# First scores of a half ahead of the last down product, turn and queries one step later, and the copies and first up product re-ordered with them

## The chip, the core and the metric

The kernel runs on one core of a Trainium2 chip. The metric is the device time of one execution in microseconds. All times below are microseconds on the clock of the profiled execution unless marked ns. The engines are TensorE (PE; its weight loads are shown as PEld), VectorE (DVE), ScalarE (ACT), GpSimd (POOL) and SyncE (SP), which issues the DMAs. Each engine runs its own instruction queue in order, and semaphores tie the queues together.

## The reference

The model is a tokenizer, one linear-attention block, one mixture of experts, then eight transformer layers and a second mixture of experts. The change lies in the eight layers, for 2 images of 288 tokens (3 tiles of 96) and 192 channels, in fp32:

```python
for l in range(8):
    out = out + msa(layernorm(out, ln1_g[l], ln1_b[l]), ...)   # 12 heads of 16
    h = layernorm(out, ln2_g[l], ln2_b[l])
    h = gelu(h @ w1[l].T + b1[l], approximate=False)            # 192 -> 768
    out = out + (h @ w2[l].T + b2[l])                           # 768 -> 192
```

In `msa` every head has its own 16x16 query, key and value weights; the scores are softmaxed over 288 keys. The kernel takes the exact row maximum of the scores out of them before the exp.

## The kernel before

The eight layers are written once as a list of steps (`half`, `body`, `begin`, `end`), and each engine runs that list with its own class: a step that has nothing for an engine is empty there. The order of calls in `half` is therefore the order of every engine's queue. The layers span about 281 to 915 of the profiled execution; the loop body (two halves) runs seven times, with an opening half before and a closing half behind it.

A **half** does the attention of one image `b` in layer `n` together with the rest of the layer of the other image `o = 1 - b`. It has two stages.

*Rows stage*, 18 units `u`. `row` (L1680 on) makes a score tile of two heads on TensorE (2 matmuls, L1689), and VectorE takes its row maximum (L1962). Beside the rows, TensorE does for image `o`: the last weighing of its attention (`weigh`, step 8) and the copy `collect` and `turn_back`/`merge` of its last four heads (u = 0 and 1), the second norm (`norm`, `apply`), at u = 4 the turn of the MLP's input (`turn`, transposes L1653, written out to `xT` by ScalarE in two chunks of channels, L1800), then from u = 6 six `up` products (L714) with ScalarE's gelu (L1840), and from u = 13 six `down` products (L1773), each second one followed by VectorE's add to the residual R (L1987). Five of the six down products lie beside rows; the last comes behind `shift` (L1700: the maxima turned to a row, copied by ScalarE, L1820, and stored into the stack by a DMA, L1595).

*Attention stage*, 9 steps `k` of four heads' scores for one key tile. `scores(k)` is two pairs of matmuls (L1716), `exps(k)` is one exp by ScalarE for each pair (L1833), `weigh(k)` is four matmuls on 32-column strips, shown as x8 (L1730). On TensorE step k issues: scores k+1, a turn back (L1737, k = 3 and 6), query products, weigh k, a turn. A pair of scores waits for the exp of the pair two before it; weigh k waits for both exps of step k. Every third step closes a quad of heads: VectorE copies it to `oT` (`collect`, L1967), TensorE turns it back, and VectorE divides and adds it to R (`merge`, L1972 to L1976).

Beside the steps, the next layer of image `o` is prepared: VectorE's and GpSimd's `norm`, `apply` at k = 0 (xn, L1929), at k = QUERY_AT - 2 the `turn` of xn and VectorE's write of `pT` (L1937), at QUERY_AT `input_parts` (the high part by ScalarE, L1810, the low part by VectorE, L1948), at QUERY_AT and QUERY_AT + 1 two `query` products each (L1666), and one step behind them `split` (high part ScalarE L1815, low part VectorE L1955) and `stack`: three DMAs for each half of the heads (L1590). The next half's row 0 waits for the first three, its row 9 for the other three. In the halves that prepare image 0, ScalarE and VectorE also make `weight_parts` at k = 0.

PSUM: rows and scores use banks 0 to 3, weighing 4 and 5, the turns, queries, values, up and down share banks 6 and 7.

Of the kernel before, what the change touches and what calls it, by code (L numbers as in the profile page):

```python
# [20 lines left out]
ACT = mybir.ActivationFunctionType  # L21
# [6 lines left out]
NT = 3  # L28
TILES = B * NT
TOK = NT * TILE  # L30
# [25 lines left out]
QUADS = 3  # L56
# [21 lines left out]
def build(nc, a, out):  # L78
    ctx = ExitStack()

    def sb(name, shape, dt=F32):
        return ctx.enter_context(nc.sbuf_tensor(name, shape, dt))
# [4 lines left out]
    with ctx:  # L87
        bank = ctx.enter_context(nc.psum_tensor("bank", [128, 8, 512], F32))
# [15 lines left out]
        xT = sb("xT", [128, 2, B, TOK])  # L104
# [122 lines left out]
        w1 = sb("w1", [128, 2, MLP])  # L227
# [433 lines left out]
        def rb(name, shape, dt=F32):  # L661
            return layer_tensors.enter_context(nc.sbuf_tensor(name, shape, dt))
# [7 lines left out]
        oT = rb("oT", [128, 2, TOK])  # L670
# [40 lines left out]
        def two_chunks(out_ap, lhs, rhs):  # L711

            for c in range(2):
                last = nc.tensor.matmul(out_ap, lhs(c), rhs(c), start=(c == 0), stop=(c == 1))  # L714
            return last
# [204 lines left out]
        def pair(name):  # L920
            return [sem(f"{name}{b}") for b in range(B)]
# [421 lines left out]
        xT_up = pair("xT_up")  # L1343
# [14 lines left out]
        pv_done = pair("pv_done")  # L1358
        o_copied = pair("o_copied")
        o_turned = pair("o_turned")  # L1360
        o_added = pair("o_added")
        up_done1 = pair("up_done1")
# [9 lines left out]
        STEPS = QUADS * NT  # L1372
        UNITS = 2 * STEPS

        MERGE_AT, APPLY_AT, UP_AT, FIRST_SHIFT, DOWN_AT = 1, 3, 6, 12, 13
        QUERY_AT = 3
        DOWNS = 2 * NT
        SIDE = 6
        WARM = 10
# [56 lines left out]
        def half(s, b, n, mlp_of, project_of, closing=False):  # L1436

            o = 1 - b
            for u in range(ROWS):
                if u == 0 and mlp_of is not None:
                    s.row_free(o, mlp_of)
                s.row(b, n, u)
                if u == FIRST_SHIFT:
                    s.shift(b, n, 0)
                    if closing:
                        for k in range(4):
                            s.first_high(k)  # L1450
                if mlp_of is None:
                    s.fill(1)
                if mlp_of is not None:
                    if u == 0:
                        s.weigh(o, mlp_of, STEPS - 1)
                        s.collect(o, mlp_of, QUADS - 1)
                    if u == MERGE_AT:
                        s.turn_back(o, mlp_of, QUADS - 1)
                        s.merge(o, mlp_of, QUADS - 1)
                        s.norm(o, mlp_of, 1)  # L1460
                    if u == APPLY_AT:
                        s.warm(b, n)
                        s.apply(o, mlp_of, 1)
                if u == APPLY_AT:
                    for j in range(NT):
                        s.values(b, n, j)
                if mlp_of is not None:
                    if u == APPLY_AT + 1:
                        s.side_free(b, n)
                        s.turn(o, mlp_of, 1)  # L1470
                    if UP_AT <= u < UP_AT + MLPC:
                        s.up(o, mlp_of, u - UP_AT)
                    if DOWN_AT <= u < DOWN_AT + DOWNS:
                        s.down(o, mlp_of, u - DOWN_AT)
            s.shift(b, n, 1)
            if mlp_of is not None:
                for k in range(ROWS - DOWN_AT, DOWNS):
                    s.down(o, mlp_of, k)
            if project_of is not None:
                s.norm(o, project_of, 0)  # L1480
            s.scores(b, n, 0)
            for k in range(STEPS):
                if k + 1 < STEPS:
                    s.scores(b, n, k + 1)
                s.exps(b, n, k)
                if k >= NT and k % NT == 0:
                    s.turn_back(b, n, k // NT - 1)
                if project_of is not None:
                    if k == 0:
                        s.apply(o, project_of, 0)  # L1490
                        if o == 0:
                            s.weight_parts(project_of)
                    if k in (QUERY_AT + 1, QUERY_AT + 2):
                        c = k - QUERY_AT - 1
                        for u in (2 * c, 2 * c + 1):
                            s.split(o, project_of, u)
                        s.stack(o, project_of, c)
                    if k == QUERY_AT:
                        s.input_parts(o, project_of)
                    if k in (QUERY_AT, QUERY_AT + 1):  # L1500
                        for u in (2 * (k - QUERY_AT), 2 * (k - QUERY_AT) + 1):
                            s.query(o, project_of, u)
                if closing:
                    if k == 0:
                        s.close_norm(o)
                    if k == 2:
                        s.close_apply(o)
                    if k == 4:
                        s.close_parts(o)
                    if k >= 5:  # L1510
                        s.first_weights(k - 5)
                if k < STEPS - 1:
                    s.weigh(b, n, k)
                if project_of is not None and k == QUERY_AT - 2:
                    s.turn(o, project_of, 0)
                if closing and k == 3:
                    s.close_turn(o)
                if k >= NT and k % NT == 0:
                    s.merge(b, n, k // NT - 1)
                if k % NT == NT - 1 and k < STEPS - 1:  # L1520
                    s.collect(b, n, k // NT)

        def begin(s):
# [119 lines left out]
        def layers_tensor(pe):  # L1643
            class Tensor(Steps):
# [111 lines left out]
                def up(self, b, n, m):  # L1756
                    if m == 0:
                        pe.wait_ge(w1_in, n * 32 + 32)
                        pe.wait_ge(xT_up[b], 2 * n + 2)
                    if m >= 2:  # L1760
                        pe.wait_ge(gelu_ready[b], n * MLPC + m - 1)
                    two_chunks(bank[:, SIDE + m % 2, 0:TOK], lambda c: w1[:, c, m * 128:(m + 1) * 128],
                               lambda c: xT[:, c, b, :]).then_inc(up_done1[b], 1)

                def down(self, b, n, k, closing=False):
                    j, second = divmod(k, 2)
# [14 lines left out]
            s = Tensor()  # L1781
# [6 lines left out]
        def layers_scalar(act):  # L1788
            class Scalar(Steps):
# [38 lines left out]
                def exps(self, b, n, k):  # L1828
                    for u in (2 * k, 2 * k + 1):
                        act.wait_ge(scores_done[b], n * UNITS + u + 1)  # L1830
                        if u >= 4:
                            act.wait_ge(pv_done[b], n * STEPS + (u - 4) // 2 + 1)
                        nc.scalar.activation(probs[0:TILE, u % 4, :, :], bank[0:TILE, 2 * (u % 2):2 * (u % 2) + 2, 0:TOK], ACT.Exp,  # L1833
                                             scale=float(DH) ** -0.5).then_inc(probs_ready[b], 1)

                def up(self, b, n, m):
                    if m == 0:
                        act.wait_ge(l_mvec_in, n * 32 + 32)
                    act.wait_ge(up_done1[b], n * MLPC + m + 1)
                    nc.scalar.activation(hidT[:, m, :], bank[:, SIDE + m % 2, 0:TOK], ACT.Gelu,  # L1840
                                         bias=m_cols[:, M_B1 + m:M_B1 + m + 1]).then_inc(gelu_ready[b], 1)
                    if m == MLPC - 1:
                        nc.scalar.activation(table_carrier[:, :], eps5[0:1, 0:1], ACT.Exp)
# [16 lines left out]
            s = Scalar()  # L1860
# [40 lines left out]
        def layers_vector(dve):  # L1901
            class Vector(Steps):
# [60 lines left out]
                                            AX.X, ALU.max, negate=True).then_inc(row_taken[b], 1)  # L1963

                def collect(self, b, n, o):
                    dve.wait_ge(pv_done[b], n * STEPS + (o + 1) * NT)
                    nc.vector.tensor_copy(oT[:, o % 2, :], bank[:, 4 + o % 2, 0:TOK]).then_inc(o_copied[b], 1)  # L1967

# [60 lines left out]
            s = Vector()  # L2029
# [66 lines left out]
        while at < B * TOK:  # L2096
            n = min(TILE - at % TILE, 128 - at % 128)
# [597 lines left out]
        @block.scalar  # L2695
        def _(act):
            tokenizer_scalar(act)
            attn_scalar(act)
            mix_scalar(act)
            layers_scalar(act)  # L2700
            mix2_scalar(act)
# [84 lines left out]
```

## Time and profile before

| what | us |
|---|---|
| timed runs, median of 3 | 1092.85 |
| timed runs, lowest and highest | 1086.31 and 1099.14 |
| profiled execution | 1074.25 |
| its span, first to last instruction | 1072.3 |
| TensorE busy | 1016.4 |
| VectorE busy | 699.5 |
| ScalarE busy | 557.8 |
| one half in the loop, s_0 to the next s_0 | 39.0 |

The TensorE clock granted over the whole execution is 0.985 of full speed, and 1.00 in the layers. A matmul's end is modelled, so the starts are the more exact numbers. "Idle before" is the time in which the engine had nothing running ahead of an instruction, with what released it.

### The profile page before, as it was taken

To read this page: it belongs to the slowest core of one execution; us is meant where nothing else is said; L and a number is where in the kernel's file an instruction comes from. 1 tells how busy PE (TensorE), PEld (TensorE's weight loads), DVE (VectorE), ACT (ScalarE), POOL (GpSimd) and SP (SyncE) were. 2 spreads that over 40 slices of the span, in tenths; PEclk is the share of its full clock that TensorE was granted. 3 is DMA by queue.
4 is the path that set the end of the run, shared out by engine and by line. 5 is a ranking of instruction groups with operands and counts; after the bars stand their busy time and mean duration, and the time that the engine had idled before them with its cause. 6 is when DMAs were issued, how large, how long until landed. Compare 5 with 4: busy or idle time off the path is not lost.

```text
span 1072.3 us, 19736 instructions
## 1 busy us (share of the span) xinstructions
PE 1016.4 (95%) x7123; PEld 794.0 (74%) x7123; DVE 699.5 (65%) x1688; ACT 557.8 (52%) x1016; POOL 81.2 (8%) x144
## 2 busy tenths in 40 slices
PE   6999999999899999999999999999999998999998
PEld 3778679999757756766766766766775775899997
DVE  0866647766866666666666666666676665586874
ACT  0543425663266466456455555556546555766562
POOL 1011010000010010100100100001001001000000
PEclk9999958999999999999999999999999999999999
DMA  9300012221221041032032041031031020432200
GB/s 353 104 2 1 1 30 82 88 87 43 62 59 34 19 106 50 1 105 50 1 105 50 1 105 50 1 105 50 7 99 50 26 71 2 136 100 69 75 1 17
DMA packets 36079, 64.19 MB, mean 60 GB/s; under 512 B 7128, under 2 KB 22016, under 8 KB 35264
## 3 DMA queue, kind: packets, MB, share of 16 engines
q1 hardware_dynamic: 36032, 63.55, 20.7%
q8 instruction: 31, 0.51, 0.2%
q14 instruction: 16, 0.13, 0.0%
HBM read 41.19 MB, written 0.44 MB: 39 GB/s over the span
## 4 chain that ended last, share of the span: by engine, by line
PE 81%; DVE 10%; ACT 5%; issue 2%; DMA 1%; POOL 0%; SPq 0%; ACTq 0%; DVEq 0%
PE bank L714 12%; PE bank L968 11%; PE bank L1716 10%; PE bank L1773 9%; PE bank L1730 8%; PE bank L1689 5%; PE bank L1035 4%; PE bank L2300 3%; DVE minus_max L1962 3%; PE bank L1666 3%; PE bank L1653 2%; PE bank L328 2%; PE bank L2301 1%; PE bank L1737 1%; ACT xT L1800 1%
## 5 line engine op out<-in xcount | busy, mean ns | idle before, releaser
L1962 DVE TENSOR_REDUCE minus_max<-bank 96x2 fp32r<-96x576 f32 x288 | 211.1, 749 | 89.2 <-PE bank L1689 88.0
L1833 ACT ACTIVATE probs<-bank 96x576 f32<-96x576 f32 x288 | 170.4, 643 | 54.8 <-PE bank L1716 51.6
L1689 PE MATMUL bank<-qk_stack 127*96 127x288 f32 x576 | 158.5, 360 | 3.8 <-DMA qk_stack<-qk_parts 1.5
L1716 PE MATMUL bank<-qk_stack 128*96 128x288 f32 x576 | 123.4, 322 | 9.5 <-ACT probs L1833 7.9
L1716 PEld LDWEIGHTS bank<-qk_stack 128*96 128x96 f32 x576 | 73.4, 161 | 72.1 <-ACT probs L1833 64.5
L714 PE MATMUL bank<-xT,w 128*128 128x288 f32 x384 | 109.5, 409 | 5.9 <-ACT xT L1800 5.9
L1689 PEld LDWEIGHTS bank<-qk_stack 127*96 127x96 f32 x576 | 83.5, 163 | 41.4 <-issue 14.8
L1773 PE MATMUL bank<-w,hidT 128*96 128x192 f32 x576 | 110.1, 328 | 0.2 <-ACT hidT L1840 0.2
L1730 PE MATMUL bank<-probs,v_ext 128*32 128x288 f32 x1152 | 99.7, 418 | 0.4 <-ACT probs L1833 0.4
L1773 PEld LDWEIGHTS bank<-w,hidT 128*96 128x96 f32 x576 | 89.2, 163 | 3.2 <-issue 2.1
L1840 ACT ACTIVATE hidT<-bank,m_cols 128x288 f32<-128x288 f32 x96 | 48.0, 500 | 79.6 <-PE bank L714 79.6
L714 PEld LDWEIGHTS bank<-xT,w 128*128 128x128 f32 x384 | 67.1, 189 | 20.6 <-issue 5.8
L968 PE MATMUL bank<-xA_parts,gate_up_parts 128*128 128x288 f32 x288 | 55.9, 303 | 0.8 <-ACT mid L2401 0.8
L1820 ACT ACTIVATE shift_rows<-bank 6x288 fp32r<-6x288 f32 x32 | 12.5, 391 | 77.5 <-PE bank L1700 77.5
L2415 ACT ACTIVATE mid<-bank,b_cols 128x576 f32<-128x576 f32 (+1 forms) x49 | 31.9, 665 | 40.2 <-PE bank L968 40.0
L2477 DVE TENSOR_TENSOR hid_low<-mid,hid_high 128x576 fp32r<-128x576 f32 (+1 forms) x61 | 37.0, 628 | 21.6 <-ACT hid_high L2395 21.2
L1824 ACT ACTIVATE v_ext<-bank 96x192 f32<-96x192 f32 x48 | 15.7, 326 | 67.3 <-PE bank L1677 67.1
L1955 DVE SCALAR_TENSOR_TENSOR qk_parts<-bank,p_cols,qk_parts 96x288 fp32r<-96x288 f32 x64 | 30.0, 509 | 26.0 <-ACT qk_parts L1815 25.3
L1880 POOL TENSOR_TENSOR veps<-mv,eps 128x3 f32<-128x3 f32 x31 | 6.0, 195 | 539.3 <-DVE mv L1923 539.3
L968 PEld LDWEIGHTS bank<-xA_parts,gate_up_parts 128*128 128x128 f32 x288 | 45.0, 195 | 1.0 <-ACT mid L2401 1.0
L1987 DVE TENSOR_TENSOR R<-R,bank 96x192 f32<-96x192 f32 x48 | 16.8, 351 | 41.2 <-PE bank L1773 41.2
L1730 PEld LDWEIGHTS bank<-probs,v_ext 128*32 128x32 f32 x1152 | 22.6, 108 | 28.1 <-issue 18.5
(345 smaller groups left out, 1919.0 us busy)
## 6 DMA issues: line engine op xcount, KB each, us to landing
qk_stack<-qk_parts SPq DMA_DIRECT2D x96, 216.0 KB, 3.6
w<-in_w SPq DMA_DIRECT2D x12, 576.0 KB, 5.0
w<-in_w_a SPq DMA_DIRECT2D x12, 384.0 KB, 4.5
patches<-in_patches SPq DMA_DIRECT2D x4, 1024.0 KB, 10.0
gate_up_w<-in_gate_up_a SPq DMA_DIRECT2D x8, 384.0 KB, 3.3
gate_up_w<-in_gate_up_b SPq DMA_DIRECT2D x16, 192.0 KB, 3.8
w<-in_w_b SPq DMA_DIRECT2D x16, 192.0 KB, 4.6
down_w<-in_down SPq DMA_DIRECT2D x8, 288.0 KB, 3.1
```

Of the source, the lines that this page charges most:

```text
L714: last = nc.tensor.matmul(out_ap, lhs(c), rhs(c), start=(c == 0), stop=(c == 1))
L968: last = nc.tensor.matmul(out_ap, w, x, start=(k == 0), stop=(k == len(passes) - 1))
L1035: last = nc.tensor.matmul(bank[0:TILE, 6 + i % 2, 0:D], hid_of(e)[:, x * F1C + c, b, tokens], down_of(e)[:, w, c, :], start=(c == 0 and x ...
L1666: last = nc.tensor.matmul(bank[0:HALF, SIDE + which, 0:TOK], qk_w_parts[:, w, c, which * HALF:(which + 1) * HALF], pT_parts[:, x, c, :], s ...
L1689: last = nc.tensor.matmul(bank[0:TILE, 2 * (u % 2) + r, 0:TOK], qk_stack[0:SHIFT_ROW, b, 2 * g + r, 0, j * TILE:(j + 1) * TILE], qk_stack[ ...
L1716: last = nc.tensor.matmul(bank[0:TILE, 2 * (u % 2) + r, 0:TOK], qk_stack[:, b, 2 * g + r, 1, t * TILE:(t + 1) * TILE], qk_stack[:, b, 2 * ...
L1730: last = nc.tensor.matmul(bank[32 * r:32 * r + 32, 4 + quad % 2, 0:TOK], v_ext[:, b * NT + t, 4 * quad + r, :], probs[:, (2 * k + r // 2) ...
L1773: last = nc.tensor.matmul(bank[0:TILE, SIDE + j % 2, 0:D], hidT[:, c, j * TILE:(j + 1) * TILE], w2[:, c, :], start=(c == 0), stop=(c == ML ...
L1833: nc.scalar.activation(probs[0:TILE, u % 4, :, :], bank[0:TILE, 2 * (u % 2):2 * (u % 2) + 2, 0:TOK], ACT.Exp, scale=float(DH) ** -0.5).the ...
L1840: nc.scalar.activation(hidT[:, m, :], bank[:, SIDE + m % 2, 0:TOK], ACT.Gelu, bias=m_cols[:, M_B1 + m:M_B1 + m + 1]).then_inc(gelu_ready[b ...
L1962: nc.vector.tensor_reduce(minus_max[:, j, 2 * g:2 * g + 2], bank[0:TILE, 2 * (u % 2):2 * (u % 2) + 2, 0:TOK], AX.X, ALU.max, negate=True). ...
L2477: nc.vector.tensor_tensor(hid2_low[:, m, b, :], mid2[:, m, b, :], hid2_high[:, m, b, :].bitcast(F32), ALU.subtract).then_inc(hid2_lo, 1)
```

## The change

`scores(b, n, 0)` moves ahead of the down products that are left over behind the rows (one of them) and of the next layer's norm. QUERY_AT goes from 3 to 4: the turn of the input, its parts, the queries, the splits and the stack's DMAs come one step later each. The first quad's `collect` stands ahead of the turn instead of behind it. The last quad's `collect` is done by ScalarE instead of VectorE. The first up product waits for one chunk of its input at a time.

```diff
--- before.py
+++ after.py
@@ -1373,7 +1373,7 @@
         UNITS = 2 * STEPS
 
         MERGE_AT, APPLY_AT, UP_AT, FIRST_SHIFT, DOWN_AT = 1, 3, 6, 12, 13
-        QUERY_AT = 3
+        QUERY_AT = 4
         DOWNS = 2 * NT
         SIDE = 6
         WARM = 10
@@ -1473,12 +1473,12 @@
                     if DOWN_AT <= u < DOWN_AT + DOWNS:
                         s.down(o, mlp_of, u - DOWN_AT)
             s.shift(b, n, 1)
+            s.scores(b, n, 0)
             if mlp_of is not None:
                 for k in range(ROWS - DOWN_AT, DOWNS):
                     s.down(o, mlp_of, k)
             if project_of is not None:
                 s.norm(o, project_of, 0)
-            s.scores(b, n, 0)
             for k in range(STEPS):
                 if k + 1 < STEPS:
                     s.scores(b, n, k + 1)
@@ -1511,13 +1511,15 @@
                         s.first_weights(k - 5)
                 if k < STEPS - 1:
                     s.weigh(b, n, k)
+                if k == NT - 1:
+                    s.collect(b, n, 0)
                 if project_of is not None and k == QUERY_AT - 2:
                     s.turn(o, project_of, 0)
                 if closing and k == 3:
                     s.close_turn(o)
                 if k >= NT and k % NT == 0:
                     s.merge(b, n, k // NT - 1)
-                if k % NT == NT - 1 and k < STEPS - 1:
+                if k % NT == NT - 1 and NT <= k < STEPS - 1:
                     s.collect(b, n, k // NT)
 
         def begin(s):
@@ -1756,11 +1758,14 @@
                 def up(self, b, n, m):
                     if m == 0:
                         pe.wait_ge(w1_in, n * 32 + 32)
-                        pe.wait_ge(xT_up[b], 2 * n + 2)
                     if m >= 2:
                         pe.wait_ge(gelu_ready[b], n * MLPC + m - 1)
-                    two_chunks(bank[:, SIDE + m % 2, 0:TOK], lambda c: w1[:, c, m * 128:(m + 1) * 128],
-                               lambda c: xT[:, c, b, :]).then_inc(up_done1[b], 1)
+                    for c in range(2):
+                        if m == 0:
+                            pe.wait_ge(xT_up[b], 2 * n + c + 1)
+                        last = nc.tensor.matmul(bank[:, SIDE + m % 2, 0:TOK], w1[:, c, m * 128:(m + 1) * 128], xT[:, c, b, :],
+                                                start=(c == 0), stop=(c == 1))
+                    last.then_inc(up_done1[b], 1)
 
                 def down(self, b, n, k, closing=False):
                     j, second = divmod(k, 2)
@@ -1833,6 +1838,12 @@
                         nc.scalar.activation(probs[0:TILE, u % 4, :, :], bank[0:TILE, 2 * (u % 2):2 * (u % 2) + 2, 0:TOK], ACT.Exp,
                                              scale=float(DH) ** -0.5).then_inc(probs_ready[b], 1)
 
+                def collect(self, b, n, o):
+                    if o < QUADS - 1:
+                        return
+                    act.wait_ge(pv_done[b], n * STEPS + STEPS)
+                    nc.scalar.activation(oT[:, o % 2, :], bank[:, 4 + o % 2, 0:TOK], ACT.Copy).then_inc(o_copied[b], 1)
+
                 def up(self, b, n, m):
                     if m == 0:
                         act.wait_ge(l_mvec_in, n * 32 + 32)
@@ -1963,6 +1974,8 @@
                                             AX.X, ALU.max, negate=True).then_inc(row_taken[b], 1)
 
                 def collect(self, b, n, o):
+                    if o == QUADS - 1:
+                        return
                     dve.wait_ge(pv_done[b], n * STEPS + (o + 1) * NT)
                     nc.vector.tensor_copy(oT[:, o % 2, :], bank[:, 4 + o % 2, 0:TOK]).then_inc(o_copied[b], 1)
```

## Rows read from the trace of the kernel before

**Rows 1.** The page's chain of waits, shares of the span by engine.
```profile
PE 81%; DVE 10%; ACT 5%; issue 2%; DMA 1%; POOL 0%; SPq 0%; ACTq 0%; DVEq 0%
```

**Rows 2.** Waits of TensorE: waiter <- released by: us in total, times, longest.
```profile
PE bank L714 <- ACT xT L1800: 5.9, 16, 0.4
```

**Rows 3.** Timeline at a boundary: start, us, engine line op, tiles xcount [idle before <-releaser].
```profile
568.98 1.18 PE L1773 MATMUL bank<-w,hidT 128*96 128x192 f32 x6
569.18 0.40 ACT L1820 ACTIVATE shift_rows<-bank 6x288 fp32r<-6x288 f32 x1 [4.64 <-PE bank L1700]
...
569.86 0.82 PE L1716 MATMUL bank<-qk_stack 128*96 128x288 f32 x4
570.20 0.35 DVE L1987 TENSOR_TENSOR R<-R,bank 96x192 f32<-96x192 f32 x1 [1.41 <-PE bank L1773]
570.46 1.19 ACT L1833 ACTIVATE probs<-bank 96x576 f32<-96x576 f32 x2 [0.88 <-PE bank L1716]
...
571.16 0.24 PEld L1716 LDWEIGHTS bank<-qk_stack 128*96 128x96 f32 x2 [0.73 <-ACT probs L1833]
...
571.70 0.24 PEld L1716 LDWEIGHTS bank<-qk_stack 128*96 128x96 f32 x2 [0.30 <-ACT probs L1833]
...
573.05 0.96 DVE L1929 TENSOR_SCALAR xn<-R,mv,rstd 96x192 f32<-96x192 f32 x3 [1.24 <-POOL rstd L1882]
...
574.24 0.70 PE L1653 MATMUL bank<-ident,xn 96*96 96x96 f32 x6
...
574.72 0.74 PE L1716 MATMUL bank<-qk_stack 128*96 128x288 f32 x4
```

**Rows 4.** Timeline of TensorE's weight loads: a second pair in step 3.
```profile
576.55 0.24 PEld L1716 LDWEIGHTS bank<-qk_stack 128*96 128x96 f32 x2 [0.29 <-ACT probs L1833]
```

**Rows 5.** Timeline from the queries to the next half's first rows.
```profile
576.39 0.77 ACT L1810 ACTIVATE pT_parts<-pT 96x288 fp32r<-96x288 f32 x2
...
576.86 0.82 DVE L1948 TENSOR_TENSOR pT_parts<-pT,pT_parts 96x288 fp32r<-96x288 f32 x2 [0.25 <-ACT pT_parts L1810]
...
577.37 0.77 PEld L1666 LDWEIGHTS bank<-pT_parts,qk_w_parts 128*96 128x96 f32 x6 [0.24 <-DVE pT_parts L1948]
...
583.27 0.49 PE L1737 MATMUL bank<-ident,oT 128*96 128x128 f32 x3
...
583.69 0.69 PE L1730 MATMUL bank<-probs,v_ext 128*32 128x288 f32 x8
583.79 0.23 DVE L1972 RECIPROCAL o_rec<-bank 96x12 f32<-96x12 f32 x1 [0.82 <-PE bank L1737]
...
584.31 0.77 PE L1716 MATMUL bank<-qk_stack 128*96 128x288 f32 x4
...
585.01 0.69 PE L1730 MATMUL bank<-probs,v_ext 128*32 128x288 f32 x8
...
585.72 0.49 PE L1689 MATMUL bank<-qk_stack 127*96 127x288 f32 x2
...
586.93 0.46 DVE L1967 COPY oT<-bank 128x288 f32<-128x288 f32 x1
```

**Rows 6.** Timeline of TensorE alone, the half before that one.
```profile
530.82 0.82 PE L1716 MATMUL bank<-qk_stack 128*96 128x288 f32 x4
...
546.51 0.49 PE L1689 MATMUL bank<-qk_stack 127*96 127x288 f32 x2
```

**Rows 7.** One line, the stack's transfers (L1590) of the first group: duration ns, landing.
```profile
L1590 SPq DMA_DIRECT2D qk_stack<-qk_parts x3: 610/617/637, 579.0 to 580.4; - x3
...
DMA to landing us min/median/max: 2.9/3.3/3.6
```

**Rows 8.** Timelines of the MLP stage, of a half and of the next.
```profile
560.03 0.75 DVE L1962 TENSOR_REDUCE minus_max<-bank 96x2 fp32r<-96x576 f32 x1 [0.48 <-PE bank L1689]
...
592.93 1.07 ACT L1800 ACTIVATE xT<-bank,m_cols 128x288 f32<-128x288 f32 x2 [0.18 <-PE bank L1653]
...
594.14 0.72 PE L714 MATMUL bank<-xT,w 128*128 128x288 f32 x2 [0.44 <-ACT xT L1800]
```

## What the change will do to the time

> **What bounds the kernel now.** I read first the page's chain of waits: TensorE carries 81% of the chain that ended last [rows 1]. So the question is what lets TensorE's in-order queue issue earlier. Then the waits by engine pair: one wait of TensorE recurs 16 times, once per MLP, 5.9 us in all, for the turned MLP input [rows 2]. Then the timeline of one half, first scores to next first scores, about 39 us. I call s_k and w_k the scores and the weighing of step k, q01 and q23 the query products, tb0 and tb1 the turns back. The profiled execution took 1074.25 us; the three timed runs have a median of 1092.85. The sum is made against the profiled one, and the saving is taken off the median unscaled.
>
> At the boundary the last down product issues at 568.98 and s_0 0.88 later, at 569.86; its exps start 0.60 on; s_1 can only start at 571.16 and its second pair at 571.70, each about 0.06 after an exp has ended [rows 3]. TensorE waits there with nothing to issue. Two more kinds of wait lie in the steps: a scores step's second pair stands 0.24 behind its first and waits for an exp on top, 0.18 in s_2, 0.29 in s_4 and in s_7, 0.30 in s_1; s_4's is shown [rows 4]. Without a wait it is 0.70 from scores to weighing and 0.62 from there to the next scores [rows 5].
>
> **Scores ahead of the last down product.** Nothing is removed; three matmuls (0.88 of issue) change places with s_0. New, on the old clock: s_0 at 568.98. ScalarE's shift copy ends at 569.58 [rows 3], so the exps start at 569.59 and 570.13 and end at 570.23 and 570.78. The down product fills 569.46 to 570.34; s_1 starts at 570.34 instead of 571.16, a gain of 0.82, its second pair at 570.83. The wait isn't shortened, it is filled.
>
> What becomes late is the next layer's input. The residual add moves from 570.20 to 570.68 (+0.48), and behind it the norm, GpSimd's part included: xn at 573.53 to 574.49 instead of 573.05 to 574.01. Today's turn issues at 574.24, when TensorE gets there [rows 3]; it would now get there at about 573.4 and wait 0.6 to 1.1 us, all later scores behind it. Alone, this edit gives its gain back. The next edit keeps it.
>
> **Turn and queries a step later.** No instruction is added. w_0 is at 571.26, s_2 at 571.89 (its second pair waits 0.19 for an exp), w_1 at 572.75, s_3 at 573.38 without the turn ahead of it (second pair 573.74, waits 0.12), w_2 at 574.17, the turn at 574.79, after the last xn: no wait. The turn takes 0.48 of issue [rows 3], so s_4 is at 575.27 and tb0 at 575.87. The first heads' copy stands ahead of the turned input on VectorE; it ends at about 575.4, as the turned product arrives, so it delays neither that nor tb0. Were the turn 0.5 later in its place, that cover would be gone and the copy would stay free: only pT would be late.
>
> Here a new wait opens. Past w_3 (576.35) and s_5 (576.98) TensorE is ready for q01 at 577.58. The input's high parts (ScalarE) stand behind step 4's exps: 576.96. The low parts (VectorE) follow 0.47 later, 577.43; the first merge now stands ahead of them, starts 0.52 after tb0 and is through at 577.4, just in time. q01 issues 0.51 after the low parts start [rows 5]: 577.94, a wait of 0.36 where there is next to none today. The splits of q23 now fall between the exps of steps 6 and 7: q23 issues at about 580.1, ScalarE splits 581.2 to 582.1, and s_7, which the next exps need, issues at 581.6: they could start at 582.25 in any case. The second merge moves to about 584.1, ahead of the next half's first row maximum.
>
> From s_1 to the next half's row 0 the same instructions issue in another order: 14.56 us today, of which 0.30 + 0.18 + 0.29 + 0.29 = 1.06 are waits, so 13.50 of issue [rows 3 to 5]. New waits: 0.25 in s_1, 0.19, 0.12, 0.36: 0.92. Row 0 at 570.34 + 14.42 = 584.76 instead of 585.72: a gain of 0.96 in this kind of half, where ScalarE and VectorE also make the weight parts. The other kind takes 15.69 from s_0 to row 0 today against 15.86 here [rows 5, 6], so 0.79 there. Seven halves of each: 12.3 us. The closing half has no queries but the same first scores: 0.8. The opening half has no down product to swap and some 0.2 of the query wait: -0.2.
>
> **The stack's transfers.** SP issues the next half's stack about 1.65 after q01 starts; the three parts go out from 579.0 to 580.4 and land within 2.9, 3.3 and 3.6 us, the last at 584.0, 1.7 ahead of row 0 [rows 5, 7]. New: first at 579.6, third at 580.95, landed at 584.55; row 0 wants it at 584.76. Margin 0.2: priced at nothing, with 0 and 0.3 per half (4.5 us) as the two ends. The Trainium skill (DMA: Bandwidth & Descriptors, Anatomy of one DMA) gives about 2.0 us plus bytes over 436 GB/s, for 216 KB an estimate of 2.5 us, which would leave 1.3 of margin; the trace shows 2.9 to 3.6 for parts issued back to back, and decides. What else SP issues stands behind the stack and has no waiter near.
>
> **Up's first product on half its input.** Both chunks of up 0 wait for both xT writes today: these run from 592.93 to 594.00, about 0.5 apart, and TensorE starts at 594.14 [rows 8]. New: the first is there at 593.5, but TensorE is at row 6 to 593.70 (0.44 of idle stand before 594.14); the second chunk issues at 594.14, as its half lands, 0.38 earlier than now. By the same steps 0.31 in the other kind. Behind it TensorE issues without a gap while VectorE idles before each row maximum [rows 8], so it lasts: 16 x 0.345 = 5.5 us, in accord with 5.9 [rows 2].
>
> **Last heads' copy on ScalarE.** The nearest row is ScalarE's copy of 288 columns from PSUM, 0.40; VectorE's takes 0.46 [rows 3, 5]. VectorE's next work, row 1's maximum, has to wait for its product to 587.3 in either order, and the merge stands behind that: priced at 0. Were it as slow as ScalarE's slower kind here (1.07 for two [rows 8]) it would cost 0.13 each, 2 us. The Trainium skill (ScalarE: Activation LUTs, Rules for kernel authors) prefers VectorE for simple arithmetic, up to about 3 times faster per element in bf16, which speaks against the move; this trace's fp32 copies show no such thing.
>
> **Sum:** 12.3 + 0.8 - 0.2 + 5.5 = 18.4 us. Profiled 1055.9; on the median 1092.85 - 18.4 = 1074.5 us, 1.7% less.
>
> **Rivals.**
> *Row 0 waits for its stack.* For: margin 0.2, and a late q01 makes the stack late too, with w_8 queued behind row 0. Against: today it is 1.7 early. At 0.3 to 0.6 per half 4.5 to 9 us go back: about 1081.
> *ScalarE's loop takes it back.* If second pairs wait longer than my 0.12 to 0.25 where tb0 and q01 no longer give slack, 0.4 more per half: 6 us, 1080. For: exps release most scores. Against: the heavy step is split in two.
> *No query wait.* 14 x 0.36 = 5 us more: 1069.
> *Nothing.* The turn waits for xn after all (0.6 to 1.1 per half, as above), and only up's gain is left: 1087.
> *Slower.* The stack lands late. A half gains about 0.88 + 0.35 = 1.23; from a last landing 0.2 + 1.23 = 1.4 later than mine it loses, at 2.2 later 12 us: 1105. For: landings grow with what is queued (2.9 to 3.6). Against: q23's parts go out over a microsecond after the first three.
>
> **How the numbers follow.** Forecast 0.50; row 0 waits 0.18; ScalarE's loop 0.12; no query wait 0.08; nothing 0.08; slower 0.04. About 1% (10.9 us) is what a measurement of this kernel can tell from no change. Faster by more: 0.50 + 0.09 + 0.10 + 0.08 = 0.77. Within: the rest of the second and third, and nothing, 0.19. Slower: 0.04. The range holds the ends of the stack, the loop and the query wait, and the spread of the timed runs (6 us either way): 1064 to 1087.
>
> **What would show it.** Right: s_1 right behind the down product; no wait of the turn on xn; a wait of q01 for pT_parts of 0.3 to 0.4; half periods of 37.9 instead of 39.1; the wait for xT between up 0's two chunks. Wrong: row 0 waiting for the stack's DMA, a turn that waits for xn, second pairs that wait over 0.4.

## The result, and the profile after

The changed kernel takes 1042.44 us (median of 4 runs, 1040.68 to 1056.35); the kernel before 1089.58 beside it (4 runs, 1081.86 to 1099.14). The ratio is 0.9585, with a 95% interval of 0.9501 to 0.9668. I had said 1074.5, and at best 1064: the change is more than twice as good as forecast. But the two profiled executions differ by less, 1074.25 against 1044.07, 30.2 us. Executions of one kernel differ by how long TensorE runs at half clock in them, and the experiments are about that. The two spans and the granted clock by slice, first the page of before, then of after (the clock's digits are tenths of full speed, one for each 40th of the span):

```profile
span 1072.3 us, 19736 instructions
...
PEclk9999958999999999999999999999999999999999
```

```profile
span 1042.0 us, 19743 instructions
...
PEclk9999989999999999999999999999999999999999
```

Both have a slice or two at low clock early on, ahead of any line that the change touches; before lost more there. Where 30.2 us went can be read off two marks, the first and the last shift product (L1700 before, L1702 after):

| stretch | before | after | difference |
|---|---|---|---|
| start to first shift product | 291.0 | 280.8 | 10.2, ahead of the change |
| first to last shift product (15 halves) | 592.2 | 573.1 | 19.1 |
| last shift product to the end | 189.1 | 188.1 | 1.0 |

So the layers gained 19.1 us and the closing 1.0, where the prediction had 18.4 in all. The other 10.2 lie ahead of every edited line. The boundary in the changed kernel, start, duration, engine, line, tiles, and idle time with its releaser:

```profile
588.58 0.29 PE L1702 MATMUL bank<-ident_r,minus_max 96*6 96x96 f32 x3
588.81 0.73 PE L1718 MATMUL bank<-qk_stack 128*96 128x288 f32 x4
588.91 0.40 ACT L1825 ACTIVATE shift_rows<-bank 6x288 fp32r<-6x288 f32 x1 [4.78 <-PE bank L1702]
589.32 1.18 ACT L1838 ACTIVATE probs<-bank 96x576 f32<-96x576 f32 x2
...
589.38 1.14 PE L1778 MATMUL bank<-w,hidT 128*96 128x192 f32 x6
590.22 0.84 PE L1718 MATMUL bank<-qk_stack 128*96 128x288 f32 x4
590.56 0.35 DVE L2000 TENSOR_TENSOR R<-R,bank 96x192 f32<-96x192 f32 x1 [2.11 <-PE bank L1778]
...
593.42 0.96 DVE L1940 TENSOR_SCALAR xn<-R,mv,rstd 96x192 f32<-96x192 f32 x3 [1.25 <-POOL rstd L1893]
...
594.52 0.70 PE L1655 MATMUL bank<-ident,xn 96*96 96x96 f32 x6
594.66 0.46 DVE L1980 COPY oT<-bank 128x288 f32<-128x288 f32 x1 [0.28 <-PE bank L1732]
```

This answers [rows 3]: the down product stands between s_0 and s_1, s_1 follows it at once, the first copy runs under the turn, and the turn stands 0.62 behind w_2 (593.90), so it waits for nothing. Then the queries, as in [rows 5]:

```profile
596.68 0.77 ACT L1815 ACTIVATE pT_parts<-pT 96x288 fp32r<-96x288 f32 x2
596.87 0.35 DVE L1989 TENSOR_TENSOR R<-R,o_tmp 96x192 f32<-96x192 f32 x1
597.16 0.82 DVE L1959 TENSOR_TENSOR pT_parts<-pT,pT_parts 96x288 fp32r<-96x288 f32 x2
...
597.67 1.02 PE L1668 MATMUL bank<-pT_parts,qk_w_parts 128*96 128x288 f32 x6 [0.26 <-DVE pT_parts L1959]
...
604.49 0.50 PE L1691 MATMUL bank<-qk_stack 127*96 127x288 f32 x2
```

The low parts start as the merge ends, q01 waits for them, and the next half's row 0 is at 604.49, 15.68 behind s_0 (the prediction: 15.78). TensorE's waits over the run answer [rows 2] (total, times, longest):

```profile
PE bank L1655 <- DVE xn L1940: 9.0, 16, 1.3
...
PE bank L1668 <- DVE pT_parts L1959: 4.1, 16, 0.3
PE bank L1691 <- DMA qk_stack<-qk_parts: 2.0, 2, 1.5
```

The wait for xT, 5.9 us before, is gone; one for pT_parts has come; the stack is waited for twice, 1.5 us in the opening half as before and 0.5 once more.

**What I read on.** The start-to-start time of the halves, taken at ScalarE's second shift copy of each, is 39.05 and 39.47 in turn in the kernel before and 37.83 and 37.93 after; the longer ones are the halves in which the weight parts are made. Two copies of before (the one ahead of them is at 569.18, [rows 3]), then two of after (behind the 588.91 above):

```profile
608.66 0.40 ACT L1820 ACTIVATE shift_rows<-bank 6x288 fp32r<-6x288 f32 x1 [4.78 <-PE bank L1700]
...
647.71 0.40 ACT L1820 ACTIVATE shift_rows<-bank 6x288 fp32r<-6x288 f32 x1 [4.64 <-PE bank L1700]
```

```profile
626.74 0.40 ACT L1825 ACTIVATE shift_rows<-bank 6x288 fp32r<-6x288 f32 x1 [4.64 <-PE bank L1702]
...
664.67 0.40 ACT L1825 ACTIVATE shift_rows<-bank 6x288 fp32r<-6x288 f32 x1 [4.78 <-PE bank L1702]
```

In a second profile of the unchanged kernel before (first experiment) some halves were 1.7 longer. That is what the rest of this document is about.

### The profile page after: what moved, and what is told of

Same layout as the page of the kernel before. It is cut to its first block, busy times and chain, and to the rows that moved or that the text cites. A ratio compares the mean times of both kernels' runs of the same rounds, so it can differ in the third digit from the quotient of the medians.

```text
span 1042.0 us, 19743 instructions
## 1 busy us (share of the span) xinstructions
PE 996.8 (96%) x7123; PEld 786.9 (76%) x7123; DVE 689.5 (66%) x1672; ACT 563.7 (54%) x1032; POOL 82.1 (8%) x144
## 4 chain that ended last, share of the span: by engine, by line
PE 79%; DVE 12%; issue 3%; ACT 3%; DMA 1%; POOL 0%; SPq 0%; ACTq 0%; DVEq 0%
PE bank L968 11%; PE bank L1766 9%; PE bank L1778 9%; PE bank L1718 7%; PE bank L1732 7%; PE bank L1691 7%; PE bank L1035 4%; PE bank L2313 3%; DVE minus_max L1973 3%; PE bank L1668 3%; PE bank L1655 2%; PE bank L714 2%; PE bank L328 2%; PE bank L2314 1%; DVE stats L1930 1%
## 5 line engine op out<-in xcount | busy, mean ns | idle before, releaser
L1718 PE MATMUL bank<-qk_stack 128*96 128x288 f32 x576 | 115.7, 319 | 0.8 <-ACT probs L1838 0.8
L1940 DVE TENSOR_SCALAR xn<-R,mv,rstd 96x192 f32<-96x192 f32 x93 | 29.6, 372 | 19.9 <-POOL rstd L1893 19.9
```

The costliest lines, as they stand in the source:

```text
L1718: last = nc.tensor.matmul(bank[0:TILE, 2 * (u % 2) + r, 0:TOK], qk_stack[:, b, 2 * g + r, 1, t * TILE:(t + 1) * TILE], qk_stack[:, b, 2 * ...
```

## Experiments

Kernels that were timed together share a chip and the runs of the kernel before. First a table of all, then the reading. A half "loses clock" where it is 1.7 us longer than the others of its kind; "early stretch" says whether the profile shows TensorE at half speed from 136.5 to 138 on until 165 to 168 us.

| kernel | halves of the two kinds, no clock lost | halves that lose clock, of 15 | early stretch | timed runs |
|---|---|---|---|---|
| before, first profile | 39.05, 39.47 | 0 | yes | 1060.3 to 1099.8 (all runs) |
| ctl_before | 39.05, 39.48 | 8 | yes | 1060.4, 1085.2, 1086.8, 1096.1 |
| scores_only | 39.35, 39.49 | 2 | no | 1064.1 to 1070.8 |
| query_only | 39.14, 39.40 | 2 | yes | 1077.0 to 1090.5 |
| scores_query | 38.26, 38.41 | 4 | no | 1052.5 to 1070.0 |
| copy_only | 39.04, 39.46 | 2 | yes | 1060.9, 1076.8, 1080.1, 1080.2 |
| after, first profile | 37.83, 37.93 | 0 | no; 7 us, from 150 to 157 | 1040.7 to 1056.4 |
| long_wait | none (40.8, 41.2 with the loss) | 15 | yes | 1087.9 to 1102.6 |
| up_only | 38.65, 38.99 | 0 | no | 1053.2, 1053.8, 1054.8, 1067.2 |
| pad_up | 39.06, 39.47 | 0 | yes | 1060.7, 1072.1 to 1076.5 |
| ctl_after, after_again | 37.83, 37.93 | 0, 0 | yes, no | 1040.8 to 1041.5 (5), 1051.1 to 1054.9 (5) |
| q01_behind | 37.86, 37.94 | 0 | yes | 1040.9, 1041.0, 1052.1 to 1056.1 |
| pad_early (twice) | 37.82, 37.93 | 0, 0 | no, no | 1042.0 to 1044.1 (12) |
| before_pads | 39.05, 39.49 | 0 | no | 1061.5 to 1062.3 |

### The two kernels again

No edit. 

> The kernel before, unchanged, under a new label. Two theories on the 10.2 us that its profiled execution lost ahead of the layers (first shift product L1700 at 291.0 against L1702 at 280.8 in the changed kernel, with the TensorE clock at half speed from 138 to 167 against 152 to 156): A, the half-speed stretch comes and goes between executions of one kernel: here the first L1700 lies somewhere between 280 and 291, and the timed spans spread with it. B, it belongs to the program: the first L1700 is at 291 again, and every timed span is near 1072. In both the layers, first to last L1700, take 592 us.

> The changed kernel, unchanged, under a new label. First to last L1702 573 us in both theories. A: the first L1702 lies anywhere between 280 and 291, and one execution in a few is some 10 us longer. B: it is at 281 again.

Neither theory had the layers right for ctl_before: first to last shift product took 605.6 us, 13.4 more than in the first profile, by the same instructions. Eight halves were 1.7 longer. The first shift product was at 288.5. Granted clock is the column behind POOL's (then DMA share and GB/s); ctl_before, one half that loses clock and one that doesn't:

```profile
435.00:440.00 5.00, 3.98 (x18) 2.49 (x17) 3.33 (x7) 2.56 (x5) 1.66 (x2) 0.82 0.00 0
440.00:445.00 5.00, 5.00 (x22) 3.98 (x22) 2.46 (x4) 1.97 (x4) 0.00 (x0) 0.84 0.00 0
...
475.00:480.00 5.00, 4.09 (x22) 2.67 (x23) 4.30 (x9) 3.21 (x6) 2.46 (x3) 1.00 0.17 47
480.00:485.00 5.00, 5.00 (x26) 4.03 (x25) 3.02 (x4) 2.04 (x5) 0.00 (x0) 1.00 0.00 0
```

And where in the half, the timeline of TensorE:

```profile
435.81 0.87 PE L1653 MATMUL bank<-ident,xn 96*128 96x96 f32 x6 [0.56 <-DVE xn L1929]
436.46 1.00 PE L1689 MATMUL bank<-qk_stack 127*96 127x288 f32 x4
437.91 2.02 PE L714 MATMUL bank<-xT,w 128*128 128x288 f32 x4 [0.44 <-ACT xT L1800]
439.32 1.09 PE L1689 MATMUL bank<-qk_stack 127*96 127x288 f32 x2
440.21 1.81 PE L714 MATMUL bank<-xT,w 128*128 128x288 f32 x4
441.64 0.64 PE L1689 MATMUL bank<-qk_stack 127*96 127x288 f32 x2
```

TensorE waits 0.56 for xn, works 1.7, waits 0.44 for xT, and then runs up 0, row 7 and most of up 1 at half speed, 1.2 instead of 2.4 GHz: up 0 to row 7 is 1.41 instead of 0.83. By the two windows above (0.82 and 0.84) it was at half speed for 1.8 us ahead of 440 and 1.6 behind it, 3.4 in all, which costs 1.7; it is back at 441.6. The Trainium skill (TensorE: Matmul & The Clock Gate, Part 1) says that the gate is set by how busy TensorE has been and lists these two levels, and the rows agree; the single gaps here are 0.56 us and less, so it is not one long gap that does it.

ctl_after lost clock only ahead of the layers (first shift product at 291.4); its halves took 573.2 us, against 573.1 in the first profile. So the early stretch comes and goes from one execution to the next (theory A).

### Does the wait ahead of up 0 let the clock fall?

Both start from the kernel before. In pad_up TensorE multiplies twice 128x128 of the identity into a bank that is free there, whose result nobody reads, ahead of up 0's waits:

```diff
                     if m == 0:
+                        idle_products(4, 2)
                         pe.wait_ge(w1_in, n * 32 + 32)
```

In long_wait up 0 stands ahead of row 6:

```diff
+                if u == UP_AT and mlp_of is not None:
+                    s.up(o, mlp_of, 0)
                 s.row(b, n, u)
...
-                    if UP_AT <= u < UP_AT + MLPC:
+                    if UP_AT < u < UP_AT + MLPC:
```

> The kernel before, with two idle products of 128x128 (the helper that the kernel uses elsewhere, into bank 4) queued ahead of up 0's wait for its input, so that TensorE works through the 0.3 to 0.44 us that it idles there; up 0 itself comes no earlier. What is asked: in the kernel before, 7 of 14 loop halves of one profile ran their first two up products and a row at half clock (a half of 40.7 to 41.2 us instead of 39.05 to 39.48), with nothing but that idle time ahead. Theory A: the idle time is what lets the clock fall: no half loses clock, all halves 39.0 to 39.5, timed runs in two groups, near 1061 and (with the early half-speed stretch ahead of the layers) near 1072. Theory B: the clock falls for another reason, and the gain in the kernels with the new up came with something else: halves of 41 us are there again, runs between 1075 and 1096.

> The kernel before with up 0 queued ahead of row 6 instead of behind it, nothing else: TensorE idles ahead of up 0 for about 0.9 us instead of 0.3 to 0.44, and row 6 follows. Theory A (the idle time ahead of up 0 lets the clock fall): nearly every half shows it, 14 or 15 halves of 41 us, timed runs near 1085 to 1100 and hardly one near 1060. Theory B (the clock falls by chance in the layers, whatever the wait): as in the kernel before, a few to half of the halves, runs from 1060 to 1100. The swap itself costs or gives under 0.1 per half by my count, since the second chunk sets up 0's end.

pad_up has no half that loses clock, and its six runs lie at 1060.7 and from 1072 to 1077, where 17 runs of the kernel before beside them went to 1099.8, five of them above 1092. Its lowest is 0.45 above the kernel before's lowest (1060.29) and its halves are as long, so the products cost no more than that. long_wait loses clock in all 15 halves, and has no run below 1087.9:

```profile
565.90 0.96 PE L1655 MATMUL bank<-ident,xn 96*128 96x96 f32 x6 [0.46 <-DVE xn L1931]
566.65 0.48 PE L1691 MATMUL bank<-qk_stack 127*96 127x288 f32 x2
567.94 2.29 PE L714 MATMUL bank<-xT,w 128*128 128x288 f32 x4 [0.81 <-ACT xT L1802]
569.61 1.58 PE L1691 MATMUL bank<-qk_stack 127*96 127x288 f32 x4
```

Wait filled: none; 0.29 in one kind of half and 0.44 in the other, as in the kernel before: some, of both kinds; 0.81 and 0.96 (with 1.1 to 1.2 of work ahead of it instead of 1.7, as row 6 comes later): all. Over all profiles it is 18 of 90 halves that lose clock in the six profiles with the old wait (five kernels), and none of 135 in the nine where up 0 waits for one chunk or the wait is filled. These halves aren't independent of each other: one profile of the kernel before has 0 of 15 and the next 8. The timed runs carry as much: none of the 12 of pad_up and of before_pads (below) is above 1077, where 30 of the kernel before's 46 beside the experiments are. Theory A stands. What isn't shown: whether the wait for xn is needed too (every kernel here has it), which halves of a kernel with the old wait lose clock, and why long_wait's first half lost a second 3.4 us, at 298, ahead of its up 0.

### The change in parts

scores_only is the kernel before with the first scores moved:

```diff
             s.shift(b, n, 1)
+            s.scores(b, n, 0)
...
-            s.scores(b, n, 0)
             for k in range(STEPS):
```

query_only has the turn and the queries a step later, and the first copy ahead of the turned input:

```diff
-        QUERY_AT = 3
+        QUERY_AT = 4
...
+                if k == NT - 1:
+                    s.collect(b, n, 0)
...
-                if k % NT == NT - 1 and k < STEPS - 1:
+                if k % NT == NT - 1 and NT <= k < STEPS - 1:
```

scores_query has both of these. up_only has TensorE's `up` chunk by chunk:

```diff
-                        pe.wait_ge(xT_up[b], 2 * n + 2)
...
+                    for c in range(2):
+                        if m == 0:
+                            pe.wait_ge(xT_up[b], 2 * n + c + 1)
```

copy_only has the last heads' copy on ScalarE:

```diff
+                    nc.scalar.activation(oT[:, o % 2, :], bank[:, 4 + o % 2, 0:TOK], ACT.Copy).then_inc(o_copied[b], 1)
...
+                    if o == QUADS - 1:
+                        return
```

> Only the first scores ahead of the last down product; turn, queries, copies and up as before. My theory: what is gained at the boundary (0.82 per half) is lost at the turn, which now waits 0.6 to 1.1 us for xn: the stage from the first shift product to the last takes within 3 us of the kernel before, 589 to 595. Rival: the turn's wait is covered by the exp loop, and this edit alone carries most of the change: 12 us less, 580.

> Turn and queries one step later, first copy ahead of the turned input; first scores still behind the last down product. Theory: nothing is gained at the boundary and q01 waits for the parts: first to last shift product 592 plus or minus 3 where no half loses clock. Rival: the evener steps alone take waits for exps out, 5 us less.

> First scores ahead and turn and queries a step later, with the first copy ahead; the old up (both chunks wait) and VectorE's last copy. By the prediction 12.3 + 0.8 - 0.2 = 12.9 us less work on TensorE's path; halves of 38.2 to 38.6. Theory A (the idle time ahead of up 0 lets the clock fall): the wait is still there, so some halves show 1.7 more and the timed runs spread over 15 us and more, from 1048. Theory B: no halves at low clock, since the clock is held by the filled gap at the boundary.

> Only the first up product on half its input. My theory: 0.345 per half, 5.5 us over 16, of which 15 lie between first and last shift product: 587. Rival: VectorE's row maxima set the pace behind up 0 and give it back: 592.

> Only the last quad's copy on ScalarE. Theory: 0, within 1 us: the first to last shift product 592 where no half loses clock, ScalarE's copy about 0.40 to 0.46 long. Rival: VectorE, freed of 0.46, brings the merge and the second norm forward, 0.2 to 0.4 per half, 3 to 6 us less.

I read these by halves that lose no clock, since the timed runs mix the order of work and the clock. scores_only: 0.30 *longer* in halves without weight parts and 0.02 in those with them. The gain at the boundary is given back at the turn; the kernel before has 16 waits and 9.1 us in this row, scores_only has

```profile
PE bank L1653 <- DVE xn L1929: 18.2, 30, 1.3
```

14 more waits, 9.1 us more, 0.65 each, in the range of 0.6 to 1.1. query_only: +0.09 and -0.07, nothing. Together (scores_query): -0.79 and -1.06. up_only: -0.40 and -0.48. copy_only: 0.00 and -0.01; [rows 5] had VectorE's copy at 0.46, and the changed kernel's by ScalarE are (min, median, max ns):

```profile
L1845 ACT ACTIVATE oT<-bank x16: 410/411/412, 302.0 to 871.4; 128x288 f32<-128x288 f32 x16
```

The parts add up: 0.79 + 0.40 = 1.19 and 1.06 + 0.48 = 1.54, and the whole change has 1.22 and 1.54. So the scores and the queries gain only together, and the last copy's move does nothing.

scores_query also shows what the forecast called its first rival. Its opening half took 39.30 (37.86 in the kernel before), and the row 0 behind it waited:

```profile
298.05 0.50 PE L1691 MATMUL bank<-qk_stack 127*96 127x288 f32 x2 [1.28 <-DMA qk_stack<-qk_parts]
```

It waits once more, 0.52, two halves on. query_only has the same two waits (1.31 and 0.51), pad_early both times two of 0.5 to 0.6, and all three profiles of the changed kernel have the later one, 0.5. Of the kernels with queries a step later only q01_behind has neither, and no kernel with the old queries has one.

### The half-speed stretch ahead of the layers

> The changed kernel once more, beside the next ones on the same chip. Halves of 37.8 and 37.9 us and no half at low clock, as in its two profiles; the timed runs in two groups, near 1041 and some 10 to 14 us above, by whether the clock falls ahead of the layers.

> The changed kernel with two idle products of 128x128 ahead of the second group of one-column products (L782) in the attention block ahead of the layers, and two behind it. In five of the nine profiles so far the clock fell there (about 136 us) for 30 us of the span. Theory: those short products leave TensorE at little work, and the idle products, 1 us in all, keep the clock: no run in the upper group, all within 3 us of 1042. Rival: the clock falls there as often as before, and the products only add 1 us.

```diff
             context(1)
+            idle_products(4, 2)
             sums(1)
+            idle_products(4, 2)
             output(0)
```

The stretch starts between 136.5 and 138 us, on code that both kernels share, behind products of one column each (L782, twelve of them). Before and up_only, windows with the granted clock as above:

```profile
136.00:138.00 2.00, 2.00 (x12) 1.30 (x11) 0.85 (x6) 0.00 (x0) 0.00 (x0) 0.63 0.93 283
138.00:140.00 2.00, 2.00 (x6) 0.79 (x4) 0.35 (x1) 0.00 (x0) 0.00 (x0) 0.50 0.37 92
```

```profile
136.00:138.00 2.00, 2.00 (x14) 1.23 (x14) 1.20 (x7) 0.00 (x0) 0.00 (x0) 1.00 0.73 261
138.00:140.00 2.00, 2.00 (x9) 0.99 (x10) 0.88 (x3) 0.90 (x3) 0.00 (x0) 1.00 0.42 114
```

It then lasts to 165 to 168 and costs 10 to 14 us, with TensorE shown as busy all the time from 120 on; of before again:

```profile
137.00:167.00 30.00, 30.00 (x126) 22.41 (x125) 14.62 (x55) 9.82 (x18) 4.79 (x12) 0.50 0.10 27
```

The expectation says five of nine profiles; it was six of ten. By the end it is eight of the thirteen profiles without idle products there, and none of three with them. A ninth, the changed kernel's first, has 7 us at half speed from 150 to 157 instead, behind the router's products, which are short too (8 columns); that place wasn't tested by itself. after_again ran at 1041.1, 1041.1, 1041.5 and at 1051.1, 1053.6, 1054.8; with the idle products six of six lay between 1042.4 and 1044.1, and six more, later and on another chip, between 1042.0 and 1043.8. They cost 1.5 to 2 us and take the upper group away. The rival is out. Which of the two pairs of products does it wasn't tried, nor whether it is the short products that let the clock fall or something else there.

### Can q01's wait be filled?

The changed kernel with the two products of q01 behind the weighing of step 4 instead of ahead of it:

```diff
-                    if k in (QUERY_AT, QUERY_AT + 1):
-                        for u in (2 * (k - QUERY_AT), 2 * (k - QUERY_AT) + 1):
+                    if k == QUERY_AT + 1:
+                        for u in (2, 3):
                             s.query(o, project_of, u)
...
                     s.weigh(b, n, k)
+                if project_of is not None and k == QUERY_AT:
+                    for u in (0, 1):
+                        s.query(o, project_of, u)
```

> The changed kernel with the first two query products behind the weighing of step 4 instead of ahead of it. Its wait for the low parts (0.43 between the end of issue of s_5 and q01 in the profile of the changed kernel) is filled by w_4. Theory: 0.3 to 0.4 per half over 14 halves, 4 to 5.5 us less than the changed kernel, halves of 37.5. Rival: q01 later means splits, exps and the stack later, so the step behind gives it back: 0.

The rival was right. Halves of 37.86 and 37.94, no gain. The wait for pT_parts comes once (0.3) instead of 16 times, and another has its place:

```profile
PE bank L1671 <- DVE qk_parts L1969: 4.8, 16, 0.8
```

q23 waits for VectorE's split of q01. q23 stands 11.02 behind s_0 (596.49 to 607.51), in the changed kernel 11.03 (588.81 to 599.84): what is filled ahead of q01 is waited for again ahead of q23. In this order the chain high part, low part, q01, split, q23 sets the pace; whether another order gains isn't shown. The stack would have been next: in each half of q01_behind row 0 stands 0.04 to 0.14 behind the landing of its last part.

### What is left when no clock is lost

before_pads is the kernel before with the idle products of both places, ahead of up 0's waits and around sums(1):

```diff
             context(1)
+            idle_products(4, 2)
             sums(1)
+            idle_products(4, 2)
...
                     if m == 0:
+                        idle_products(4, 2)
                         pe.wait_ge(w1_in, n * 32 + 32)
```

pad_early_again is pad_early without an edit.

> The kernel before with both kinds of idle products: two ahead of up 0's wait and two plus two around the second group of one-column products ahead of the layers. Both places where the clock fell are filled, the order of the work is the old one. My account of the result: the change is worth about 20 us by its order, and the rest of the measured difference is clock that the kernel before loses in some executions. Then all runs lie within 3 us of 1062, and the padded changed kernel is 18 to 21 us below it. Rival: some of the difference is neither order nor these two places, and runs above 1070 remain.

> The changed kernel with the idle products ahead of the layers, again, beside the padded kernel before on the same chip: all runs near 1043, none in the upper group, 18 to 21 us below the padded kernel before.

before_pads: 1061.97 us, six runs from 1061.45 to 1062.29. pad_early_again: 1042.86, six runs from 1042.00 to 1043.78. The order of the work is worth 19.1 us, 1.8%; the groups are narrow, so nothing else of any size is left. (pad_early_again lost another 3.4 us of clock behind the layers, at 898.5, which cost it about 0.5.) The fastest unpadded runs of all say the same: 1060.3 against 1040.7, 19.6. The kernel before beside them had a median of 1085.36 (11 runs), from 1060.82 to 1096.40. The old order loses 23 us at the median to the clock, and the idle products at the two places give that back.

## Why the prediction was wrong

**The sum was right, what it was taken from was not.** The step that failed is the sentence that takes the saving off the median unscaled. [rows 1 to 8] are of an execution whose layers lost no clock; the median of 1092.85 belongs to executions that lost some 31 us (the same order of work takes 1061.97 with the clock kept up). In the sum's own terms, the clock that the old order loses stood in it at nothing, and it measured 23 us at the median (1085.36 against 1061.97). I saw the profiled 1074.25 lie 12 us below the fastest timed run shown and didn't ask why. An edit that takes away a wait is worth more there than its length: 0.44 us of wait let 1.7 us go. Not all of the measured 47 us is the edit's: the early stretch isn't touched by it, the changed kernel had it in one of its four runs here and, by their times, in 6 of 14 over all its unpadded runs. That share is luck.

**No rival had the clock.** I had read the granted clock as 1.00 in the layers and 0.985 over all, and took it for a constant. The row in [rows 8] that shows 0.44 of idle time, with 0.57 for xn 1.7 us earlier, was priced at its length only. No half of that trace loses clock, so I could have had the question but not the price.

**Scores ahead of the last down product.** I said that s_1 would stand 1.36 behind s_0 and that alone the edit gives its gain back. Measured 1.41, and alone it makes the halves 0.30 and 0.02 longer. Right.

**Turn and queries a step later.** Priced for both edits together 0.79 and 0.96 a half; measured 0.79 and 1.06. The positions behind s_0, forecast and measured: s_3 4.40 and 4.30, turn 5.81 and 5.71, tb0 6.89 and 6.78, q01 8.96 and 8.86, row 0 15.78 and 15.68. The 0.1 arises in s_1: from it to the weighing it is 0.77 (590.22 to 590.99), so its second pair waits 0.07, where I had 0.25. q01's wait of 0.36 is 0.26 in the row above. That the halves with weight parts gain more was right as well.

**The stack.** Forecast to land 0.2 before row 0 wants it. Measured: last part issued at 600.68, landed 3.56 later, at 604.23, and row 0 at 604.49. How close that is, the weight loads of row 0 show: the wait over the run, the load of this half, and that of [rows 5]'s half in the kernel before:

```profile
PEld bank L1691 <- DMA qk_stack<-qk_parts: 9.8, 15, 1.7
...
604.49 0.24 PEld L1691 LDWEIGHTS bank<-qk_stack 127*96 127x96 f32 x2 [0.55 <-DMA qk_stack<-qk_parts]
```

```profile
585.71 0.24 PEld L1689 LDWEIGHTS bank<-qk_stack 127*96 127x96 f32 x2 [0.55 <-issue]
```

The last part now lands in the 0.55 us ahead of the load, in nearly every half, but the load isn't late by it: the same gap of 0.55 stood there before the change, and row 0 follows the weighing by 0.72 (603.77 to 604.49) against 0.71. Where the part lands later, it is a wait. In all three profiles of the changed kernel it does so in the same half, where the last part takes 4.3 us instead of 3.6:

```profile
377.23 0.50 PE L1691 MATMUL bank<-qk_stack 127*96 127x288 f32 x2 [0.53 <-DMA qk_stack<-qk_parts]
```

In the kernel before the last part took 4.4 once as well, and the slack of 1.7 swallowed it. So nothing was the right price for 14 of 15 halves, and the margin as close as said; the first rival came true in one. Why these transfers are longer isn't known. The prediction's estimate of 2.5 us is from a section of the Trainium skill (DMA: Bandwidth & Descriptors, Anatomy of one DMA) on transfers that GpSimd issues; these are issued by SP, and the trace's 2.9 to 3.6 decided rightly.

**Up's first product.** Priced 0.31 and 0.38, measured 0.40 and 0.48 by halves that lose no clock, 1.4 us more over the run. I let the second chunk start 0.14 behind its xT write, as TensorE did behind the wait for both. In up_only it waits for nothing: up 0 starts at 577.19, its second chunk 0.56 later at 577.75, and the xT write ends at 577.52. This term was mis-sized by a quarter, and as a term of the time by far more, since the wait that it took away is the one behind which halves lose clock.

**The last copy.** Priced 0, measured 0.

**The sum.** Forecast 18.4 us; measured 20.1 between the profiles from the first shift product on, and 19.1 between the two kernels with idle products. As an account of the order of work it was right to within 10%; as a forecast of the median it lacked the clock.

## What to carry to other kernels

Compare the profiled time with the timed runs before using either: where the profiled one is outside the runs, profile the same kernel again and compare loop turns among each other, since the difference may be a state of TensorE's clock that the edit will remove or bring. A short wait close behind another can cost more in clock than in waiting; filling it with idle products tests that, and cost under 0.5 us in 1060 here, where TensorE would have waited. Where an in-order queue is reordered to fill a wait, name what gets later by it (here the next norm, half a microsecond), and move its consumer in the same edit: alone, neither edit gained.

## What the runs showed of the hardware that I had not expected

TensorE's clock fell to half for 3.4 us behind a wait of 0.47 to 0.57 us, 1.7 us of work and a second wait of 0.29 or 0.44, in 18 of 90 halves, in none of 135 with the second wait filled or gone, and in 15 of 15 with 0.81 or 0.96 in its place and less work between. Ahead of the layers it fell for some 30 us in 8 of 13 profiles, behind twelve products of one column, with TensorE shown as busy (in the kernel before's profile from 120 us on); with four idle products around these none of 18 timed runs (12 of the changed kernel, 6 of the kernel before) lies in an upper group.
